# Attention scores by head and segment on tiles of 64 rows, keys without zero padding, moves by half, and a new order of sums and normalisation on GpSimd

## The chip, the cores and the metric

The kernel runs on one core of a Trainium2 chip. The metric is the device time in microseconds. TensorE is called PE here, its weight loads PEld, VectorE DVE, ScalarE ACT, GpSimd POOL, and SP is SyncE, whose queue issues all DMAs of this kernel.

## What is computed

One transformer layer on x of shape (4, 1024, 128), post-norm. Attention has 16 heads of 64 dimensions in segments of 64 tokens; each segment sees itself causally and 16 learned memory keys and values per head. A gated sum over 8 experts follows.

```python
xn = rmsnorm(x, norm_w);  q, k, v = split(xn @ w_qkv);  q, k = rope(q), rope(k)
k_s = concat(pm_k, k per segment);  v_s = concat(pm_v, v per segment)     # 16 + 64 keys
attn = softmax(where(allowed, q_s @ k_s.T * 64**-0.5, min))
x1 = layernorm(x + (attn @ v_s) @ w_out + b_out)
w = softmax(x1 @ gate_w + gate_b);  w = w * (w >= 0.1);  w = w / (sum(w) or 1)
out = layernorm(x1 + sum over e of w[:, e] * (x1 @ expert_w[e] + expert_b[e]))
```

## The kernel before

**Tiling.** There are 8 groups (g), each of 128 token positions of all four batch rows, so 512 tokens (`GTOK`). A group has 8 steps (u = 0 to 7): step u takes half `h = u // 4` of the heads (8 heads, four pairs c) of batch row `t = u % 4`. Every engine runs the same list of steps, `run(engine, step)`, from g = -1, which only fills the pipeline; groups 2 to 6 (3 to 6 on DVE) are a loop in hardware. In step n = 8g + u the engines work on different jobs: PE forms the scores of n, transposes the probabilities of n - 1, projects out n - 3, attends n - 2, runs half an expert row of the group before, and projects job n + 6 of the queries and keys (`LEAD_QK`); the rotary embedding is applied to job n + 5 (`LEAD_ROPE`).

**Rotary jobs.** A group has 8 projection jobs i, four for each half h; `kind(i)` is even for a query job, odd for a key job, and `kind(i) // 2` selects four heads. The columns of the weights are ordered so that a projection writes the even elements of four heads (32 rows each) to bank eo = 0 and the odd elements to eo = 1. DVE forms four products from them (`rope`, L813, two in part 0, two in part 1), POOL subtracts one pair (even half, L484) and adds the other (odd half, L485) into `roped`, and `add_done` counts the job once. SP then issues the moves (`moves`, L254, issued at L378): a query job 4 DMAs of 64 rows, two per half, a key job 8 of 32 rows. In `qT` and `kbd` rows 0 to 63 hold the even elements of a pair of heads, rows 64 to 127 the odd ones.

**Scores.** `kbd` holds the keys of two heads of a pair side by side, 80 columns each, block-diagonal: where the rows of one head meet the columns of the other there are zeros, cleared once (`k_cleared`: POOL's memset of `kbd[0]`, L455, and ACT's copy into `kbd[1]`, L582). A score matmul (L1068) has 128 rows, 64 queries and 160 key columns; there are 8 in a step, after two matmuls that write the mask. A matmul of type f32 shows as two records. Bank `c // 2` of `ps_s` holds head pairs c. `place_pm` (L507) lays the memory keys into every segment.

**Per step after the scores.** DVE takes the row maxima (L833), ACT eight exponentials with row sums (L570), DVE the reciprocals `rden` (L872), POOL normalises (`normalize`, L416 and L418), PE transposes (L1014), ACT copies (L517, L519), PE attends (L1039) and ACT copies the output (L525). The next step's scores wait for `exp_done`.

**Order on POOL and SP.** From group 1 on POOL normalises, then (where due) forms `rstd1` or `rstd2`, then both rotary sums, then adds experts; in group 0 both sums stand ahead of the normalisation. In u = 1 the RMS normalisation of the next x_in (L445 to L451) stands ahead of all that, in u = 6 the residual bias (L462). SP works in program order: in u = 0 and 3 the loads for the next group (x_in, cos and sin), then the wait for `add_done` and the moves of the step's job, then a store if one is due. `roped` has four buffers, `prod` two.

**Start.** In g = -1 ACT copies five halves of the first four jobs itself (`COPIED_FIRST`, L609), SP moves the others. The first scores wait for both.

Of the kernel before, what the change touches and what calls it, by code (L numbers as in the profile page):

```python
# [8 lines left out]
ALU = mybir.AluOpType  # L9
# [3 lines left out]
P = 128  # L13
# [17 lines left out]
Q_MOVES, K_MOVES = 4, 8  # L31
# [3 lines left out]
COPIED_FIRST = ((0, 0), (0, 1), (2, 1), (3, 0), (3, 1))  # L35
# [3 lines left out]
def post_norm_layer(nc, x, norm_w, wqk, wv, pmk, pmv, w_out, gate_w, expert_w, row_bias, expert_bias, cos, sin, mask,  # L39
                    ident, ident_bf, pick, out):  # L40
    ctx = ExitStack()
    with ctx:
# [22 lines left out]
        pmk_sb = sb("pmk_sb", [P, 2 * CH, 2, PM])  # L65
# [27 lines left out]
        kbd = [sb(f"kbd{h}", [P, CH, 2, TILES * SEGS, KEYS]) for h in range(2)]  # L93
# [56 lines left out]
        k_cleared = [sem(f"k_cleared{h}") for h in range(2)]  # L150
# [32 lines left out]
        add_done = sem("add_done")  # L183
# [70 lines left out]
        def moves(i, eo):  # L254

            h, c0 = i // 4, 2 * (kind(i) // 2)
            here = roped[:, i % ROPED, eo, :]
            if kind(i) % 2 == 0:
                return [(qT[h][64 * eo:64 * eo + 64, c0 + c, :], here[64 * c:64 * c + 64, :]) for c in range(2)]
            rows = [64 * eo + 32 * (head % 2) for head in range(4)]  # L260
            return [(kbd[h][row:row + 32, c0 + head // 2, head % 2, :, 0:SEG],
                     here[32 * head:32 * head + 32, :].rearrange("p (s k) -> p s k", k=SEG))
                    for head, row in enumerate(rows)]
# [5 lines left out]
        def placed(i, groups):  # L269

            return 16 * ((K_MOVES if kind(i) % 2 else Q_MOVES) * groups
                         - sum(len(moves(i, eo)) for eo in range(2) if (i, eo) in COPIED_FIRST))

# [41 lines left out]
        def _(sp):  # L315
# [29 lines left out]
            def step(g, u):  # L345
                n = 8 * g + u
                if u in (0, 3) and inside(g + 1, GROUPS):
                    h = u // 3
                    span = rows(g + 1)
                    wait(sp, rope_done, 2 * (8 * g + 4 * h + 4))  # L350
                    if u == 0 and not at(g, u, -1, 0):
                        wait(sp, xn_done, JOBS * (g + 1))
                        sp.dma_start(x_in[:, :, :], x[:, span, :].rearrange("b p d -> p b d")).then_inc(x_loaded, 16)
                    for i, table in enumerate((cos, sin)):
                        sp.dma_start(angle[h][:, i, :], table[:, span]).then_inc(angle_loaded[h], 16)
                if at(g, u, -1, 0):
# [40 lines left out]
        def _(pool):  # L397
# [42 lines left out]
            def step(g, u):  # L440
# [13 lines left out]
                if at(g, u, -1, 1):  # L454
                    pool.memset(kbd[0][:, :, :, :, :], 0.0).then_inc(k_cleared[0], 1)  # L455
# [8 lines left out]
                starting = isinstance(g, int) and g < 1  # L464
                if inside(n) and not starting:
                    normalize(n, u % 2)
                if pair(g, u, AT_R1):
# [3 lines left out]
                m = n + LEAD_ROPE  # L471
                if inside(m):

                    i = (u + LEAD_ROPE) % JOBS
                    r = i % 2
                    before = (i - ROPED) % JOBS
                    q = i % ROPED
                    groups = g + 2 if ROPED <= i < LEAD_ROPE else g + 1
                    wait(pool, moved[before], placed(before, groups))
                    for eo in range(2):  # L480
                        if isinstance(m, int) and copied_first(m - ROPED, eo):
                            pool.wait_ge(moved_first, COPIED_FIRST.index((m - ROPED, eo)) + 1)
                    pool.wait_ge(rope_done, 2 * (m + 1))
                    pool.tensor_tensor(roped[:, q, 0, :], prod[:, r, 0, :], prod[:, r, 1, :], ALU.subtract)  # L484
                    pool.tensor_tensor(roped[:, q, 1, :], prod[:, r, 2, :], prod[:, r, 3, :], ALU.add  # L485
                                       ).then_inc(add_done, 1)
                if inside(n) and starting:
                    normalize(n, u % 2)
# [17 lines left out]
        def _(act):  # L506
            def place_pm(h):  # L507

                nc.scalar.copy(kbd[h][:, :, :, :, SEG:KEYS].rearrange("p c h s k -> p (c h) s k"),
                               pmk_sb[:, CH * h:CH * h + CH, :, :].rearrange("p c h k -> p (c h) k").unsqueeze(2)  # L510
                               .to_broadcast([P, 2 * CH, TILES * SEGS, PM])).then_inc(pm_placed, 1)
# [28 lines left out]
            def step(g, u):  # L540
# [10 lines left out]
                if at(g, u, -1, 2):  # L551
# [7 lines left out]
                    act.wait_ge(ld["pmk"], 16)  # L559
                    for h in (1, 0):  # L560
                        act.wait_ge(k_cleared[h], 1)
                        place_pm(h)
                if inside(n - 1):
                    copy_probs(n - 1, (u - 1) % JOBS)
                if inside(n):
# [3 lines left out]
                    for i in range(HALF):  # L569
                        last = nc.scalar.activation(prob[:, r, i, :], score[:, i // 4, i % 4, :], ACT.Exp,  # L570
                                                    bias=neg_max[:, r, i:i + 1], accum_out=den[:, r, i:i + 1])
# [7 lines left out]
                if at(g, u, -1, 0):  # L579
                    act.wait_ge(const_set, 4)  # L580
                    cleared = kbd[1][:, :, :, :, :].rearrange("p c h s k -> p (c h s k)")
                    nc.scalar.copy(cleared, zero[:, 0:1].to_broadcast([P, CH * 2 * TILES * SEGS * KEYS])  # L582
                                   ).then_inc(k_cleared[1], 1)
# [19 lines left out]
                for eo in range(2):  # L603
                    if copied_first(m, eo):
                        act.wait_ge(add_done, m + 1)
                        if kind(m) % 2:
                            act.wait_ge(k_cleared[0], 1)
# [13 lines left out]
        def _(dve):  # L621
# [176 lines left out]
            def rope(g, u, part):  # L798
# [6 lines left out]
                if part == 0:  # L805
# [3 lines left out]
                    wait(dve, add_done, m - 1)  # L809
                bank = qk_bank(m)  # L810
                dve.wait_ge(qk_ready[part], m + 1)
                for k, trig in ((0, 0), (2, 1)) if part == 0 else ((1, 1), (3, 0)):
# [3 lines left out]
                        angle[h][:, trig, :].unsqueeze(1).to_broadcast([P, TILES, P]), ALU.mult)  # L816
                last.then_inc(rope_done, 1)

            def step(g, u):
# [10 lines left out]
                if inside(n):  # L830
                    r = u % 2
                    dve.wait_ge(s_ready, n + 1)
                    nc.vector.tensor_reduce(neg_max[:, r, :].rearrange("p (b i) -> p b i", b=2), score, AX.X,  # L833
# [111 lines left out]
        def _(pe):  # L945
# [99 lines left out]
            def step(g, u):  # L1045
# [3 lines left out]
                if inside(n):  # L1049
# [195 lines left out]
```

## Time and profile before

| | |
|---|---|
| median of three runs | 582.56 us (582.41 to 585.0) |
| the profiled execution | 581.74 us, span of the trace 579.9 us |
| busy share of the span | PE 89%, PEld 71%, DVE 69%, ACT 66%, POOL 63% |
| chain that ended last, by engine | PE 53%, DVE 13%, ACT 12%, issue 7%, POOL 6%, DMA 4%, SP's queue 3% |
| DMA | 44.70 MB, mean busy share of the engines 30% |

The busy share is a mean over a start (until the first scores at 42.77 us), a first group, six middle groups of about 64 us each and a last group with a tail without scores. PE's records are pipelined, so its busy time is no measure of its peak. The chain's shares tell who was on the path; what an edit on that path is worth has to be read in the stretch in which it lies.

### The profile page before, as it was taken

The numbers are of one execution on the slowest core, as the hardware profiler recorded it, in microseconds if no ns is written. First come the engines' busy times: TensorE is split into PE (matmuls) and PEld (weight loads), VectorE is DVE, ScalarE is ACT, GpSimd is POOL, SyncE is SP. The second block draws the span as 40 slices with busy tenths as digits, with TensorE's granted clock in tenths as the row PEclk, the third lists the DMA queues.
The fourth block names the chain that finished last, engine by engine and source line by source line (L and its number), as shares of the span: only waits on it lengthen the run. The fifth ranks groups of instructions, "written<-read, shape, count | busy, mean of one in ns | idle before, by whom it ended". The sixth has DMA issues, their size and how long they took to land.

```text
span 579.9 us, 15713 instructions
## 1 busy us (share of the span) xinstructions
PE 518.5 (89%) x5168; PEld 412.5 (71%) x5168; DVE 401.2 (69%) x950; ACT 381.4 (66%) x1644; POOL 365.9 (63%) x458
## 2 busy tenths in 40 slices
PE   0767888999999999999999999999999999989872
PEld 0535666768888878787787878787887888767661
DVE  4954588756777767776868677686866677654476
ACT  6386766777767766866677666776676767656310
POOL 4544656575658666757767576856777575755434
PEclk9997999999999999999999999999999999999987
DMA  7041633224232423332342413342323423130000
GB/s 210 0 118 38 150 85 84 64 71 106 67 83 74 105 70 83 89 93 62 81 99 68 113 45 76 97 108 52 96 69 81 99 59 95 47 94 10 12 1 27
DMA packets 99624, 44.70 MB, mean 77 GB/s; under 512 B 72224, under 2 KB 91296, under 8 KB 99584
## 3 DMA queue, kind: packets, MB, share of 16 engines
q1 hardware_dynamic: 99584, 44.20, 30.3%
q8 instruction: 21, 0.34, 0.3%
q14 instruction: 19, 0.16, 0.1%
HBM read 9.83 MB, written 2.10 MB: 21 GB/s over the span
## 4 chain that ended last, share of the span: by engine, by line
PE 53%; DVE 13%; ACT 12%; issue 7%; POOL 6%; DMA 4%; SPq 3%; POOLq 0%; DVEq 0%; ACTq 0%
PE ps_s L1068 9%; ACT prob L570 6%; PE ps_o L1039 5%; PE ps_p L1029 5%; PE ps_qk L969 4%; DVE prod L813 4%; PE ps_t L1014 4%; PE ps_qk L971 3%; PE ps_qk L970 3%; DVE x L699 3%; SPq L378 2%; PE ps_qk L1000 2%; ACT values L590 2%; DMA x_in<-in_x 2%; PE ps_s L1063 2%
## 5 line engine op out<-in xcount | busy, mean ns | idle before, releaser
L813 DVE TENSOR_TENSOR prod<-ps_qk,angle 128x512 f32<-128x512 f32 x248 | 155.8, 679 | 10.5 <-PE ps_qk L971 8.6
L570 ACT ACTIVATE prob<-ps_s,neg_max 128x80 f32<-128x80 f32 x512 | 160.3, 356 | 2.0 <-DVE neg_max L833 2.0
L416 POOL TENSOR_TENSOR prob_seg<-prob,rden 128x512 f32<-128x512 f32 x64 | 66.8, 1043 | 141.2 <-DVE rden L872 141.2
L570 ACT ACTIVATION_READ_ACCUMULATOR prob<-ps_s,neg_max 128x1 f32 x512 | 121.0, 236 | 0.0
L590 ACT COPY values<-ps_v 64x256 f32<-64x256 f32 x256 | 94.0, 367 | 40.1 <-PE ps_v L957 36.7
L833 DVE TENSOR_REDUCE neg_max<-ps_s 128x8 f32<-128x640 f32 x64 | 52.5, 821 | 84.2 <-PE ps_s L1068 84.2
L484 POOL TENSOR_TENSOR roped<-prod 128x512 f32<-128x512 f32 x64 | 83.5, 1304 | 33.2 <-DVE prod L813 32.9
L517 ACT COPY probT_seg<-ps_t 128x512 f32<-128x512 f32 x64 | 37.5, 586 | 101.6 <-PE ps_v L1018 101.4
L1068 PE MATMUL ps_s<-kbd,qT 128*64 128x160 f32 x1024 | 84.8, 308 | 0.0
L485 POOL TENSOR_TENSOR roped<-prod 128x512 f32<-128x512 f32 x64 | 84.4, 1319 | 0.0
L1068 PEld LDWEIGHTS ps_s<-kbd,qT 128*64 128x64 f32 x1024 | 65.5, 138 | 13.8 <-issue 13.6
L1039 PE MATMUL ps_o<-probT_seg,values 64*64 64x64 f32 x2048 | 73.5, 221 | 0.0
L1039 PEld LDWEIGHTS ps_o<-probT_seg,values 64*64 64x64 f32 x2048 | 64.7, 134 | 7.8 <-issue 0.2
L1029 PE MATMUL ps_p<-wout_sb,outT 128*128 128x128 f32 x512 | 67.6, 275 | 0.0
L969 PE MATMUL ps_qk<-xT_hi,wqk_hi 128*128 128x512 f32 x124 | 55.4, 447 | 12.9 <-DVE xT_lo L826 5.6
L1029 PEld LDWEIGHTS ps_p<-wout_sb,outT 128*128 128x128 f32 x512 | 62.3, 192 | 0.0
L971 PE MATMUL ps_qk<-xT_hi,wqk_lo 128*128 128x512 f32 x124 | 49.9, 402 | 0.0
L1014 PE MATMUL ps_t<-ident_sb,prob_seg 128*128 128x128 f32 x256 | 41.9, 286 | 8.8 <-POOL prob_pm L418 8.8
L970 PE MATMUL ps_qk<-xT_lo,wqk_hi 128*128 128x512 f32 x124 | 49.6, 400 | 0.0
L525 ACT COPY outT<-ps_o 128x512 f32<-128x512 f32 x64 | 40.3, 630 | 6.5 <-PE ps_o L1039 6.5
L969 PEld LDWEIGHTS ps_qk<-xT_hi,wqk_hi 128*128 128x128 f32 x124 | 23.7, 191 | 28.4 <-DVE prod L813 7.4
L1014 PEld LDWEIGHTS ps_t<-ident_sb,prob_seg 128*128 128x128 f32 x256 | 26.9, 140 | 23.7 <-POOL prob_pm L418 11.8
(119 smaller groups left out, 942.0 us busy)
## 6 DMA issues: line engine op xcount, KB each, us to landing
kbd<-roped SPq DMA_DIRECT2D x252, 64.0 KB, 2.1
qT<-roped SPq DMA_DIRECT2D x120, 128.0 KB, 2.3
x_in<-in_x SPq DMA_DIRECT2D x8, 256.0 KB, 2.9
x_res<-in_x SPq DMA_DIRECT2D x8, 256.0 KB, 2.8
out_dram<-r_x SPq DMA_DIRECT2D x16, 128.0 KB, 1.9
angle<-in_cos SPq DMA_DIRECT2D x16, 64.0 KB, 2.4
angle<-in_sin SPq DMA_DIRECT2D x16, 64.0 KB, 2.4
qT<-in_wqk SPq DMA_DIRECT2D x2, 256.0 KB, 5.4
```

The lines of the kernel that those rows point to most:

```text
L484: pool.tensor_tensor(roped[:, q, 0, :], prod[:, r, 0, :], prod[:, r, 1, :], ALU.subtract)
L485: pool.tensor_tensor(roped[:, q, 1, :], prod[:, r, 2, :], prod[:, r, 3, :], ALU.add).then_inc(add_done, 1)
L570: last = nc.scalar.activation(prob[:, r, i, :], score[:, i // 4, i % 4, :], ACT.Exp, bias=neg_max[:, r, i:i + 1], accum_out=den[:, r, i:i ...
L590: last = nc.scalar.copy(values[DH * hp:DH * hp + DH, (u + LEAD_QK) % JOBS, s, :, :].rearrange("p c d -> p (c d)"), ps_v[SEG * s:SEG * s + ...
L813: last = nc.vector.tensor_tensor(prod[:, r, k, :].rearrange("p (t q) -> p t q", q=P), bank[:, part, :].rearrange("p (t q) -> p t q", q=P), ...
L969: mm(bank[:, eo, :], wqk_hi[:, w, :], xT_hi[:, :], start=True, stop=False)
L970: mm(bank[:, eo, :], wqk_hi[:, w, :], xT_lo[:, :], start=False, stop=False)
L971: mm(bank[:, eo, :], wqk_lo[:, w, :], xT_hi[:, :], start=False, stop=True).then_inc(qk_ready[eo], 1)
L1014: nc.tensor.transpose(ps_t[:, 0, P * c:P * c + P], prob_seg[:, r, 2 * c:2 * c + 2, :].rearrange("p a k -> p (a k)"), ident_sb[:, :])
L1029: last = mm(dst, outT[:, i % 2, c, :], wout_sb[:, CH * h + c, :], start=False, stop=h == 1 and c == CH - 1, skip_group_check=True)
L1039: last = mm(ps_o[rows, 0, P * c + SEG * s:P * c + SEG * s + SEG], values[rows, i, s, c, :], probT_seg[rows, i % 2, c, SEG * s:SEG * s + SE ...
L1068: last = mm(ps_s[SEG * s:SEG * s + SEG, c // 2, 2 * KEYS * (c % 2):2 * KEYS * (c % 2 + 1)], qT[h][:, c, tok:tok + SEG], kbd[h][:, c, :, t ...
```

## The change

- A score matmul takes one head: 64 rows, 64 queries, 80 key columns; 16 in a step instead of 8. `qT` and `kT` hold the 64 elements of one head of a pair in rows 0 to 63 (even elements in 0 to 31, odd ones in 32 to 63), the other head in rows 64 to 127. The scores of a pair's first heads go to one bank of `ps_s`, those of the second heads to the other; the exponentials and the maxima index accordingly.
- `kbd` becomes `kT` without the zero blocks; both clears and `k_cleared` go, `place_pm` writes half as much, and the memory keys are loaded by four DMAs.
- Query jobs have 8 moves of 32 rows as key jobs have. `add_done` becomes a pair: SP waits for the even sum, issues the even moves, then waits for the odd sum. DVE signals its third product (`sin_done`).
- POOL forms the even sum, normalises, forms the odd sum, then rstd1 and rstd2, in all groups.
- ACT copies one half job at the start, (3, 1), instead of five.

```diff
-Q_MOVES, K_MOVES = 4, 8
+MOVES = 8
-COPIED_FIRST = ((0, 0), (0, 1), (2, 1), (3, 0), (3, 1))
+COPIED_FIRST = ((3, 1),)
...
-        kbd = [sb(f"kbd{h}", [P, CH, 2, TILES * SEGS, KEYS]) for h in range(2)]
+        kT = [sb(f"kT{h}", [P, CH, TILES * SEGS, KEYS]) for h in range(2)]
...
-            here = roped[:, i % ROPED, eo, :]
-            if kind(i) % 2 == 0:
-                return [(qT[h][64 * eo:64 * eo + 64, c0 + c, :], here[64 * c:64 * c + 64, :]) for c in range(2)]
-            rows = [64 * eo + 32 * (head % 2) for head in range(4)]
...
+            pairs = []
+            for head in range(4):
+                row, c = 64 * (head % 2) + 32 * eo, c0 + head // 2
+                here = roped[32 * head:32 * head + 32, i % ROPED, eo, :]
+                if kind(i) % 2:
+                    pairs.append((kT[h][row:row + 32, c, :, 0:SEG], here.rearrange("p (s k) -> p s k", k=SEG)))
+                else:
+                    pairs.append((qT[h][row:row + 32, c, :], here))
+            return pairs
...
-                sp.dma_start(pmk_sb[:, :, :, :].rearrange("p a b c -> p (a b c)"), pmk).then_inc(ld["pmk"], 16)
+                for eo in range(2):
+                    for hp in range(2):
+                        heads = pmk[64 * eo + 32 * hp:64 * eo + 32 * hp + 32, :].rearrange(
+                            "p (a b c) -> p a b c", b=2, c=PM)
+                        row = 64 * hp + 32 * eo
+                        sp.dma_start(pmk_sb[row:row + 32, :, :], heads[:, :, hp, :]).then_inc(ld["pmk"], 16)
...
-                    if at(g, u, -1, 4) or at(g, u, 0, 0):
-                        sp.wait_ge(k_cleared[h], 1)
-                    sp.wait_ge(add_done, m + 1)
                     for eo in range(2):
+                        sp.wait_ge(add_done[eo], m + 1)
                         if not copied_first(m, eo):
...
-                if at(g, u, -1, 1):
-                    pool.memset(kbd[0][:, :, :, :, :], 0.0).then_inc(k_cleared[0], 1)
...
-                starting = isinstance(g, int) and g < 1
-                if inside(n) and not starting:
+                    pool.wait_ge(sin_done, m + 1)
+                    pool.tensor_tensor(roped[:, q, 0, :], prod[:, r, 0, :], prod[:, r, 1, :], ALU.subtract
+                                       ).then_inc(add_done[0], 1)
+                if inside(n):
                     normalize(n, u % 2)
+                if inside(m):
+                    pool.wait_ge(rope_done, 2 * (m + 1))
+                    pool.tensor_tensor(roped[:, q, 1, :], prod[:, r, 2, :], prod[:, r, 3, :], ALU.add
+                                       ).then_inc(add_done[1], 1)
                 if pair(g, u, AT_R1):
                     rstd1(*pair(g, u, AT_R1))
...
-                if at(g, u, -1, 0):
-                    act.wait_ge(const_set, 4)
-                    cleared = kbd[1][:, :, :, :, :].rearrange("p c h s k -> p (c h s k)")
...
-                            tok = t * P + SEG * s
-                            last = mm(ps_s[SEG * s:SEG * s + SEG, c // 2, 2 * KEYS * (c % 2):2 * KEYS * (c % 2 + 1)],
-                                      qT[h][:, c, tok:tok + SEG], kbd[h][:, c, :, t * SEGS + s, :], start=False,
-                                      stop=True, skip_group_check=True)
+                            for hp in range(2):
+                                rows, cols = slice(DH * hp, DH * hp + DH), slice(SEG * s, SEG * s + SEG)
+                                tok = t * P + SEG * s
+                                last = mm(score[cols, hp, c, :], qT[h][rows, c, tok:tok + SEG],
+                                          kT[h][rows, c, t * SEGS + s, :], start=False, stop=True,
+                                          skip_group_check=True)
```

## Rows read from the trace of the kernel before

**Rows 1.** The page, busy time of the engines, and PE's clock in 40 slices.
```profile
PE 518.5 (89%) x5168; PEld 412.5 (71%) x5168; DVE 401.2 (69%) x950; ACT 381.4 (66%) x1644; POOL 365.9 (63%) x458
...
PEclk9997999999999999999999999999999999999987
```

**Rows 2.** Windows, a middle group and the last: busy us (records) by engine, clock.
```profile
287.60:351.70 64.10, 63.14 (x646) 50.82 (x648) 46.81 (x116) 45.36 (x203) 44.30 (x57) 1.00 0.33 82
479.80:544.00 64.20, 59.57 (x675) 48.10 (x675) 38.11 (x110) 39.77 (x193) 36.49 (x52) 1.00 0.22 54
```

**Rows 3.** Waits of PE, 223.5 to 479.9 us: total, times, longest.
```profile
PE ps_qk L969 <- DVE z L769: 2.0, 4, 0.6
```

**Rows 4.** The chain in order of time, 280 to 304 us: start, us, what.
```profile
281.60 0.89 PE ps_p L1029 x8
282.50 1.08 PE ps_o L1039 x32
...
287.59 1.24 PE ps_s L1068 x16
...
300.26 2.84 DMA x_in<-in_x
```

**Rows 5.** Timelines of PE, cut at 287.53, 287.86 and 282.44 us: records begun.
```profile
287.52 0.36 PE L1068 MATMUL ps_s<-kbd,qT 128*64 128x160 f32 x2
...
287.52 0.63 PE L1068 MATMUL ps_s<-kbd,qT 128*64 128x160 f32 x6
...
282.43 0.27 PE L1039 MATMUL ps_o<-probT_seg,values 64*64 64x64 f32 x2
```

**Rows 6.** Timeline of one step (u = 7): start, us, operation [idle before, releaser].
```profile
288.76 0.66 PE L1014 MATMUL ps_t<-ident_sb,prob_seg 128*128 128x128 f32 x4
...
289.99 2.47 DVE L813 TENSOR_TENSOR prod<-ps_qk,angle 128x512 f32<-128x512 f32 x4
290.04 0.27 ACT L519 COPY probT_pm<-ps_v 128x128 f32<-128x128 f32 x1
...
292.83 0.20 DVE L872 RECIPROCAL rden<-den 128x8 f32<-128x8 f32 x1 [0.37 <-ACT prob L570]
...
293.20 1.04 POOL L416 TENSOR_TENSOR prob_seg<-prob,rden 128x512 f32<-128x512 f32 x1 [4.29 <-DVE rden L872]
...
294.20 0.40 POOL L418 TENSOR_TENSOR prob_pm<-prob,rden 128x128 f32<-128x128 f32 x1
...
295.52 0.66 PE L1014 MATMUL ps_t<-ident_sb,prob_seg 128*128 128x128 f32 x4
...
295.79 1.28 POOL L485 TENSOR_TENSOR roped<-prod 128x512 f32<-128x512 f32 x1
```

**Rows 7.** The start: timeline, and one row by tile (min/median/max ns).
```profile
2.04 4.46 ACT L582 COPY kbd<-zero 128x5120 f32<-128x5120 f32 x1
...
11.18 4.36 POOL L455 MEMSET kbd<- 128x5120 f32 x1
...
18.09 0.79 PE L969 MATMUL ps_qk<-xT_hi,wqk_hi 128*128 128x512 f32 x1 [5.62 <-DVE xT_lo L826]
...
39.59 2.51 ACT L609 COPY qT<-roped 64x512 f32<-64x512 f32 x4
...
42.77 2.40 PE L1068 MATMUL ps_s<-kbd,qT 128*64 128x160 f32 x16
...
L637 DVE CAST wqk_hi<-qT x4: 427/912/6382, 7.9 to 35.2; 128x512 fp32r<-128x512 f32 x4
```

**Rows 8.** Waits of PE in the first group, 42 to 108 us.
```profile
PE ps_t L1014 <- POOL prob_pm L418: 8.1, 6, 2.5
```

**Rows 9.** Line 378 (the moves): SP's time for an issue in ns, landing in us.
```profile
L378 SPq DMA_DIRECT2D kbd<-roped x252: 585/611/1643, 28.6 to 509.9; - x126
L378 SPq DMA_DIRECT2D qT<-roped x120: 461/597/1463, 36.6 to 514.3; - x120
...
DMA to landing us min/median/max: 2.0/2.1/4.6
```

More of the change, by code:

```diff
@@ L64, in post_norm_layer @@
         norm_sb = sb("norm_sb", [P, 1])
-        pmk_sb = sb("pmk_sb", [P, 2 * CH, 2, PM])
+        pmk_sb = sb("pmk_sb", [P, 2 * CH, PM])
         pmv_sb = sb("pmv_sb", [P, 2 * CH, 2 * PM])
@@ L149, in post_norm_layer @@
                                           "mask", "ident", "identb", "pick", "row_bias", "exp_bias")}
-        k_cleared = [sem(f"k_cleared{h}") for h in range(2)]
         pm_placed = sem("pm_placed")
@@ L182, in post_norm_layer @@
         rope_done = sem("rope_done")
-        add_done = sem("add_done")
+        sin_done = sem("sin_done")
+        add_done = [sem(f"add_done{eo}") for eo in range(2)]
         moved = [sem(f"moved{i}") for i in range(JOBS)]
@@ L256, in moves @@
             h, c0 = i // 4, 2 * (kind(i) // 2)
-            here = roped[:, i % ROPED, eo, :]
-            if kind(i) % 2 == 0:
-                return [(qT[h][64 * eo:64 * eo + 64, c0 + c, :], here[64 * c:64 * c + 64, :]) for c in range(2)]
-            rows = [64 * eo + 32 * (head % 2) for head in range(4)]
-            return [(kbd[h][row:row + 32, c0 + head // 2, head % 2, :, 0:SEG],
-                     here[32 * head:32 * head + 32, :].rearrange("p (s k) -> p s k", k=SEG))
-                    for head, row in enumerate(rows)]
+            pairs = []
[7 more added lines that the diff above has]
+            return pairs
         def copied_first(m, eo):
@@ L269, in placed @@
         def placed(i, groups):
-            return 16 * ((K_MOVES if kind(i) % 2 else Q_MOVES) * groups
+            return 16 * (MOVES * groups
                          - sum(len(moves(i, eo)) for eo in range(2) if (i, eo) in COPIED_FIRST))
@@ L463, in step @@
                         [P, TILES, DIM]), ALU.add).then_inc(xres_biased, 1)
-                starting = isinstance(g, int) and g < 1
-                if inside(n) and not starting:
+                m = n + LEAD_ROPE
+                i = (u + LEAD_ROPE) % JOBS
+                if inside(m):
+                    r, q = i % 2, i % ROPED
+                    before = (i - ROPED) % JOBS
+                    groups = g + 2 if ROPED <= i < LEAD_ROPE else g + 1
+                    wait(pool, moved[before], placed(before, groups))
+                    for eo in range(2):
+                        if copied_first(m - ROPED, eo):
+                            pool.wait_ge(moved_first, COPIED_FIRST.index((m - ROPED, eo)) + 1)
+                    pool.wait_ge(sin_done, m + 1)
+                    pool.tensor_tensor(roped[:, q, 0, :], prod[:, r, 0, :], prod[:, r, 1, :], ALU.subtract
+                                       ).then_inc(add_done[0], 1)
+                if inside(n):
                     normalize(n, u % 2)
+                if inside(m):
+                    pool.wait_ge(rope_done, 2 * (m + 1))
+                    pool.tensor_tensor(roped[:, q, 1, :], prod[:, r, 2, :], prod[:, r, 3, :], ALU.add
+                                       ).then_inc(add_done[1], 1)
                 if pair(g, u, AT_R1):
@@ L470, in step @@
                     rstd2(*pair(g, u, AT_R2))
[L471 to L488, printed above, removed]
                 if half(g, u) and half(g, u)[1] % 2:
@@ L507, in place_pm @@
             def place_pm(h):
-                nc.scalar.copy(kbd[h][:, :, :, :, SEG:KEYS].rearrange("p c h s k -> p (c h) s k"),
-                               pmk_sb[:, CH * h:CH * h + CH, :, :].rearrange("p c h k -> p (c h) k").unsqueeze(2)
-                               .to_broadcast([P, 2 * CH, TILES * SEGS, PM])).then_inc(pm_placed, 1)
+                nc.scalar.copy(kT[h][:, :, :, SEG:KEYS], pmk_sb[:, CH * h:CH * h + CH, :].unsqueeze(2)
+                               .to_broadcast([P, CH, TILES * SEGS, PM])).then_inc(pm_placed, 1)
             def copy_probs(n, i):
@@ L558, in step @@
                     nc.scalar.copy(flat_hi, wv_raw).then_inc(wv_rounded, 1)
-                    act.wait_ge(ld["pmk"], 16)
-                    for h in (1, 0):
-                        act.wait_ge(k_cleared[h], 1)
+                    act.wait_ge(ld["pmk"], 64)
+                    for h in range(2):
                         place_pm(h)
@@ L569, in step @@
                     for i in range(HALF):
-                        last = nc.scalar.activation(prob[:, r, i, :], score[:, i // 4, i % 4, :], ACT.Exp,
+                        last = nc.scalar.activation(prob[:, r, i, :], score[:, i % 2, i // 2, :], ACT.Exp,
                                                     bias=neg_max[:, r, i:i + 1], accum_out=den[:, r, i:i + 1])
@@ L578, in step @@
                     copy_output(n - 2, u % 2)
-                if at(g, u, -1, 0):
-                    act.wait_ge(const_set, 4)
-                    cleared = kbd[1][:, :, :, :, :].rearrange("p c h s k -> p (c h s k)")
-                    nc.scalar.copy(cleared, zero[:, 0:1].to_broadcast([P, CH * 2 * TILES * SEGS * KEYS])
-                                   ).then_inc(k_cleared[1], 1)
                 v = n + LEAD_QK
@@ L604, in step @@
                     if copied_first(m, eo):
-                        act.wait_ge(add_done, m + 1)
-                        if kind(m) % 2:
-                            act.wait_ge(k_cleared[0], 1)
+                        act.wait_ge(add_done[eo], m + 1)
                         for dst, src in moves(m, eo):
@@ L808, in rope @@
                         dve.wait_ge(angle_loaded[h], 32 * (group + 1))
-                    wait(dve, add_done, m - 1)
+                    wait(dve, add_done[1], m - 1)
                 bank = qk_bank(m)
@@ L816, in rope @@
                         angle[h][:, trig, :].unsqueeze(1).to_broadcast([P, TILES, P]), ALU.mult)
+                    if k == 1:
+                        last.then_inc(sin_done, 1)
                 last.then_inc(rope_done, 1)
@@ L832, in step @@
                     dve.wait_ge(s_ready, n + 1)
-                    nc.vector.tensor_reduce(neg_max[:, r, :].rearrange("p (b i) -> p b i", b=2), score, AX.X,
+                    nc.vector.tensor_reduce(neg_max[:, r, :].rearrange("p (i b) -> p b i", b=2), score, AX.X,
                                             ALU.max, negate=True).then_inc(max_done, 1)
```

## The prediction

> **What bounds the kernel now.** I read first the page's busy line with the slices, then the windows by group of 64 us, then the waits of PE, then the chain in order of time. PE is busy in 89% of the span and its clock stays at the full 2.4 GHz through the middle [rows 1]. The mean hides three parts. In the six middle groups PE is busy 63.14 of 64.10 us while DVE, ACT and POOL stand at 44 to 47 [rows 2]: PE is the bound there, and the next engine would allow 47 if it never waited. What PE does wait for is small: the largest wait is 2.0 us in four such groups, for DVE's weighing of the experts [rows 3]. Before about 100 us, and from 500 us on, PE waits for others, so there chains count, not PE's work. One chain leaves PE in every middle group: the odd sum on POOL, SP's moves, then the load of the next x_in (300.26), which SP issues only behind those moves [rows 4].
>
> **The score block on PE.** This is the largest term. Today a step has 16 records of 128 rows by 64 columns of the array, 160 keys wide (half of them zero padding), and the block takes 1.24 us up to the next operation. Records that use the whole array cost 0.89 us for eight of 128 columns, so 0.87 ns a column [rows 4]. Records on half the columns begin in twos: two have begun 20 ns into the block, six after 0.34 us [rows 5]. So I read the 16 records as 8 rounds of two side by side: 8 x 160 x 0.87 ns = 1.11 us, and 0.13 is left for start and drain. The attention-times-values block, 32 records of 64x64 on the two diagonal quarters, also begins in twos [rows 5]: 16 x 64 x 0.87 ns = 0.89 of its 1.08 us, 0.19 left.
>
> After the change there are 32 records, 80 wide, which go round all four quarters. The rows show two quarters of different rows and columns side by side, and two column halves over the same rows; they do not show two row halves over the same columns. If all four run at once, 8 rounds x 80 x 0.87 ns = 0.56 us plus 0.13 to 0.19 gives about 0.72. If only two run at once, 16 rounds give 1.11 plus 0.16, so 1.27, no gain. If none overlap, 32 x 70 ns give 2.23 plus 0.16, so 2.4. I take four at once, as each kind of neighbour that the rows do show was independent, and the two row halves write different banks: **0.52 us less a step**. The ends 0.72 and 2.4 stay for the range.
>
> A rule of the skill speaks for a smaller gain. The Trainium skill, "TensorE: Matmul & The Clock Gate", section "Wait — 56ns, not 53.3ns?", says that the starts of matmuls never come closer than about 25 ns; by that 32 records cost at least 0.80 us and the block 0.94, 0.3 saved instead of 0.52. The rows with two starts inside 20 ns speak against it for different tiles.
>
> **POOL's order.** Rows 6 show a step. After neg_max the four products take 2.47 us; rden follows at 292.83 when the exponentials are done; POOL has stood idle for 4.29 us, then normalises (1.04 and 0.40), then forms both sums (1.28 for one). The new even sum needs three products. They end near 291.85, the sum near 293.15, and normalisation, which could start at 293.20, starts there or up to 0.3 later: its cover is POOL's idle time, and the cost without that cover is 1.28. Where POOL has x_in to normalise or the residual bias to add before it, I estimate up to 1.0. Behind the normalisation wait PE's transposes: normalised at 294.60, wanted at 295.52 [rows 6], 0.92 to spare. The score at the head of this step gets 0.52 faster for both sides, but the next score, which stands between, also shrinks by 0.52, so some 0.1 to 0.4 is left: the tightest steps may wait a few tenths. The odd sum ends 1.28 earlier, unless the even sum pushes it. rstd1 and rstd2 now stand behind the odd sum; DVE's layernorm may wait some tenths once a group. I put these new waits at **1.0 us a group**, bounds 0 and 3.
>
> **Moves.** A q job has 8 moves of 32 rows instead of 4 of 64. SP needs about 0.60 us an issue, and a move lands in 2.1 us [rows 9]. The even four now leave while POOL normalises, and four remain behind the odd sum, as many as a q job has now, half as many as a k job. So x_in behind them (issue to landing 2.84 us, [rows 4]) goes out about 1.2 us earlier: the squares, and with them the exponentials of that step, come earlier, and PE's wait for the experts' weighing (up to 0.6 a group, [rows 3]) should go: **-0.5 a group**. SP's added issues, 16 a group, are 10 us in 60, in time in which SP waits for POOL. SP's new wait for the even sum holds nothing: the odd moves, x_in and the stores stood behind the later wait already. If that cover fails, the first score of a half waits for its last moves, 0.6 us for each issue late.
>
> **Start.** ACT's clear of kbd[1] (4.46 us ahead of the squares) and POOL's memset of kbd[0] (4.36) go. Of the four casts of 128x512 by DVE the shortest took 0.43 us, and the one during the memset 6.38 [rows 7]; it stood ahead of xT_lo and so of the first projection at 18.09. The Trainium skill, "SBUF — State Buffer", calls the port pair of VectorE and GpSimd an exclusive lock, held for a whole instruction; the two rows agree, and the remaining memset of bias_rows still blocks for its own short time. Of the 5.95 us the cast can give back I leave one to that memset and put the first projection at 13, so the first products at 15: about 5 us earlier. But ACT now copies one half job instead of five (12 copies of 0.62 us become 4), so SP issues 28 moves before the first scores where it issued 12. Three products of 0.62 and a sum of 1.28 end near 18.3; 28 x 0.65 us (0.61, [rows 9], and the gap) is 18.2, the last lands 1.5 after that: 38.0, the mask 0.5, first scores at 38.5 instead of 42.77 [rows 7]. Four small loads of pmk instead of one cost SP 1.3 us ahead of wqk23, which is not yet wanted. **Start -4.3**, bounds -1.5 (if the products come 2.8 later) and -6.
>
> **First group** (42.8 to 105). Here POOL forms both sums ahead of the normalisation and PE waits for that, 8.1 us in six waits [rows 8]. Now only the even sum stands ahead, -1.28 where POOL is late. But the odd half's moves, which the score of the second half needs, now go behind the normalisation. I take 2.5 us from seven scores (some hidden), 1.0 from the first, which ran at 1.2 GHz (2.40 us, [rows 7]), and 3.0 from POOL: **-6.5**, bounds -3 and -10.
>
> **Middle groups**, six of eight steps: 48 x 0.52 = -25.0; x_in -3.0; new waits +6.0: **-22.0**. **Last group**: PE is busy 59.57 of 64.20 [rows 2], and as the projections run out the step becomes a loop of score, maximum, exponential and normalisation: of 8 x 0.52 I take **-3.0**. The tail is untouched. The sum is -35.8. The profiled execution took 581.74 us (span 579.9), 0.8 below the median of 582.56, so it gives 545.9, and on the scale of the median 546.8: **547**, its own range 540 to 554.
>
> **Rivals.** (1) *The quarters do not all overlap.* For it: no row shows two row halves over the same columns. Two at a time keep PE at 1.27, and only the start, the first group's POOL part and a little remain, -11: 572. A pace of the attention block (1.08 for 32 records) saves 0.16 x 56 = 9 more: 563. With the skill's 25 ns it would be about 555. (2) *The handover becomes the bound.* PE shrinks, but there is a loop: from the copies' end (290.31), where the exponentials start, to the end of the normalisation (294.60) is 4.29 us, and from the transposes' start (288.76) to the copies' end 1.55 [rows 6], 5.84 in all and 6.2 with the even sum in front, while the mean step would be 7.5 and the shortest (6.77 from one mask to the next, my estimate from the transposes' starts 288.76 and 295.52) 6.25. If normalisation comes 0.3 to 0.5 late in every step, or the moves come late twice a group, 56 x 0.25 = 14 us return: 561. For it: the other engines at 75% with in-order queues; against it: the mean step has 1.3 to spare. (3) *Slower*: if the two row halves over the same columns take turns and the column halves too, the block is 2.4 us, +1.15 in 56 steps, 64, less 11 from the rest: 635. It decides from a block of 1.44 us (1.24 + 11/56). Against it: both existing blocks run in twos.
>
> **Chances.** Forecast (540 to 554) 0.56, rival 2 (554 to 568) 0.19, rival 1 (554 to 575) 0.15, better than 540 0.04, no change because gains and new waits cancel 0.02, slower 0.04. About 0.5% is what a measurement can tell from no change. Faster 0.94, same 0.02, slower 0.04. The range 537 to 569 leaves out some 0.04 below and 0.12 above.
>
> **What would show it.** In the new trace the score block should last 0.70 to 0.80 us in the chain, with four records begun within 30 ns; middle groups 59 to 61 us; DVE's cast at the start 0.4; first scores near 38.5; the even sum ending within 0.3 us of rden; x_in 1 us earlier against the odd sum. A block of 1.1 or more makes rival 1 true; a short block with groups over 62 us and waits of the transposes for prob_pm makes rival 2 true.

## The result and the profile after

The changed kernel takes **565.14 us** (median of four runs, 564.31 to 567.33) against 582.93 of the kernel before in the same job: ratio 0.9694, 95% interval 0.9658 to 0.9731. That is faster, but by 17.8 us where the forecast said 36: outside its own range (540 to 554) and inside the wide one (537 to 569). The profiled execution has a span of 565.5 us.

The page of the kernel after: busy time, PE's clock in 40 slices, and the DMA queue that loads PE's code (packets, MB, share).

```profile
PE 494.9 (88%) x6192; PEld 398.4 (70%) x6192; DVE 383.6 (68%) x950; ACT 372.1 (66%) x1635; POOL 358.8 (63%) x457
...
PEclk9979998999999997999989997999979999989986
...
q8 instruction: 61, 1.00, 0.8%
```

PE did lose 23.6 us of busy time against [rows 1]. But its clock now has dents in the middle, where it had none, and 61 packets of code were loaded. In the kernel before the same line read 21 packets.

Windows of the kernel after: the six middle groups as one stretch (from the first scores of the second group to those of the last), one middle group, and the last.

```profile
96.30:473.33 377.03, 356.48 (x4614) 292.00 (x4613) 264.49 (x668) 273.82 (x1221) 259.62 (x323) 0.96 0.33 85
281.47:346.49 65.02, 60.71 (x774) 49.77 (x773) 44.92 (x115) 45.58 (x203) 44.53 (x56) 0.95 0.32 82
472.70:537.00 64.30, 56.47 (x821) 46.18 (x819) 36.45 (x114) 37.81 (x178) 36.99 (x56) 0.97 0.18 45
```

The middle group answers to [rows 2]: 65.0 us where it was 64.1, although PE is busy 2.4 us less in it. The same stretch of six groups took 381.10 us before (105.40 to 486.50). So the middle gained 4.1 us, where 22.0 were forecast. The waits of PE over the whole span say what stands there (total, times, longest):

```profile
PE ps_s L1058 <- issue: 9.0, 4, 2.5
...
PE ps_s L1065 <- issue: 7.2, 4, 2.6
PE ps_t L1009 <- POOL prob_pm L423: 7.2, 8, 1.7
PE ps_s L1058 <- DMA qT<-roped: 6.6, 3, 4.4
...
PE ps_qk L964 <- DVE z L762: 2.1, 5, 0.9
```

Two of the four largest are waits for nothing that the profile shows, four times each. L1058 is the mask in front of the scores, L1065 the scores. The chain in order of time (start, us, what) shows one of the four places:

```profile
206.97 0.71 PE ps_s L1065 x32
...
212.75 0.24 PE ps_qk L966
212.98 2.04 issue
215.02 0.39 PE ps_s L1058 x2
215.41 0.30 PE ps_s L1065 x8
215.71 2.64 issue
218.35 1.08 PE ps_s L1065 x24
219.43 1.04 PE ps_t L1009 x4
```

In a quiet step the score block takes 0.71 us. At 212.98 PE has issued the last product of u = 7 and stops for 2.04 us; it begins u = 0 of the next group, and stops again for 2.64 in the middle of the score block. What follows runs slower: four transposes take 1.04 us instead of 0.59. Windows of the same run, ahead of the stop and behind it, give the granted clock (third number from the end):

```profile
206.90:212.90 6.00, 6.00 (x90) 5.04 (x89) 5.18 (x13) 4.28 (x21) 2.53 (x3) 1.00 0.29 72
...
218.35:222.00 3.65, 3.65 (x34) 3.19 (x35) 0.82 (x1) 1.20 (x6) 0.00 (x0) 0.50 0.45 128
```

2.4 GHz before, 1.2 GHz behind. The other three places are at 278, 343 and 408 us. They are the four jumps from the end of PE's loop (groups 2 to 6) back to its head. The two steps around a jump take 20.5 us, and 13.9 where there is no jump, so one jump costs 6.6 us and the four **26 us**. The stops themselves are 16.2 us of that (9.0 and 7.2); most of the rest is work at the lower clock (experiment 1).

The start of the kernel after: DVE's casts by tile (min/median/max ns), the first projection, and the end of the chain that leads to the first scores.

```profile
L630 DVE CAST wqk_hi<-qT x4: 426/427/428, 9.4 to 31.1; 128x512 fp32r<-128x512 f32 x4
```

```profile
12.89 0.80 PE L964 MATMUL ps_qk<-xT_hi,wqk_hi 128*128 128x512 f32 x1 [2.90 <-DVE xT_lo L821]
```

```profile
34.82 0.59 SPq L383
...
35.46 2.01 DMA qT<-roped
...
38.29 1.32 PE ps_s L1065 x32
```

The first scores come at 38.22 (38.5 was forecast; the chain counts them from the end of the mask, 38.29): SP's issues of 0.59 us stand one behind the other from 18.0 on, and the last move lands in 2.01.

### The profile page after: what moved, and what is told of

Read it like the earlier page. It is cut to its first block, busy times and chain, and to the rows that moved or that the text cites. A ratio compares the mean times of both kernels' runs of the same rounds, so it can differ in the third digit from the quotient of the medians.

```text
span 565.5 us, 17907 instructions
## 1 busy us (share of the span) xinstructions
PE 494.9 (88%) x6192; PEld 398.4 (70%) x6192; DVE 383.6 (68%) x950; ACT 372.1 (66%) x1635; POOL 358.8 (63%) x457
## 4 chain that ended last, share of the span: by engine, by line
PE 62%; DVE 10%; POOL 9%; issue 8%; ACT 6%; DMA 3%; SPq 2%; POOLq 0%; DVEq 0%; ACTq 0%
PE ps_o L1034 8%; PE ps_p L1024 7%; PE ps_s L1065 7%; PE ps_t L1009 5%; PE ps_qk L964 5%; PE ps_qk L966 4%; PE ps_qk L965 4%; DVE prod L806 4%; ACT prob L570 3%; PE ps_s L1058 2%; PE ps_p L1021 2%; PE ps_qk L995 2%; POOL roped L485 2%; PE ps_v L952 2%; PE ps_v L950 2%
## 5 line engine op out<-in xcount | busy, mean ns | idle before, releaser
L479 POOL TENSOR_TENSOR roped<-prod 128x512 f32<-128x512 f32 x64 | 82.3, 1286 | 135.9 <-DVE prod L806 135.8
L485 POOL TENSOR_TENSOR roped<-prod 128x512 f32<-128x512 f32 x64 | 82.5, 1290 | 0.0
L1024 PE MATMUL ps_p<-wout_sb,outT 128*128 128x128 f32 x512 | 69.1, 279 | 0.0
L1024 PEld LDWEIGHTS ps_p<-wout_sb,outT 128*128 128x128 f32 x512 | 64.2, 197 | 0.0
L1065 PE MATMUL ps_s<-kT,qT 64*64 64x80 f32 x2048 | 54.5, 246 | 7.2 <-issue 7.2
L1065 PEld LDWEIGHTS ps_s<-kT,qT 64*64 64x64 f32 x2048 | 42.8, 140 | 22.3 <-issue 22.3
L1009 PE MATMUL ps_t<-ident_sb,prob_seg 128*128 128x128 f32 x256 | 44.5, 299 | 7.2 <-POOL prob_pm L423 7.2
L1058 PE MATMUL ps_s<-mask_sb,identb_sb 128*128 128x256 bf16 x128 | 25.9, 285 | 15.7 <-issue 9.0
```

Of the source, the lines that this page charges most:

```text
L1009: nc.tensor.transpose(ps_t[:, 0, P * c:P * c + P], prob_seg[:, r, 2 * c:2 * c + 2, :].rearrange("p a k -> p (a k)"), ident_sb[:, :])
L1024: last = mm(dst, outT[:, i % 2, c, :], wout_sb[:, CH * h + c, :], start=False, stop=h == 1 and c == CH - 1, skip_group_check=True)
L1065: last = mm(score[cols, hp, c, :], qT[h][rows, c, tok:tok + SEG], kT[h][rows, c, t * SEGS + s, :], start=False, stop=True, skip_group_chec ...
```

## The experiments

**Theory A**: PE's loop body no longer stays where PE keeps its code. It has 774 matmul records a group where it had 646 ([rows 2], windows above), each with its own weight load. Counted in the program, the body grew from 1387 to 1641 instructions, and the whole body is loaded anew in every turn of the loop; after the jump PE waits for it. **Theory B** (rival 2): the handover, with POOL's new order and SP's eight moves a job, became the bound and the stops only show it. **Theory C** (rival 1): the quarters of the array are slower than assumed.

**1. The changed kernel with PE's loop written out.** The eight groups stand one behind the other in PE's program; the other engines keep their loops.

```
-            run(pe, step)
+            run(pe, step, GROUPS - 1)
```

> The changed kernel with the program of PE alone written out for all groups, without the hardware loop over groups 2 to 6; the other engines keep theirs. In the changed kernel the groups that end at a back edge of PE's loop take 6.6 us more over steps 7 and 0 (20.5 instead of 13.9), four times. Theory A (PE's loop body has become too long for its instruction buffer and is fetched again at each back edge): the four stalls go, 565 less 4 x 6.6 gives 539 to 543, and the packets of the instruction queue fall at the places of the back edges. Theory B (the stall is a wait on data at the head of the half, for the last moves or the late normalisation, made by the new order): nothing changes, 563 to 567.

540.97 us, ratio 0.9281 (0.9248 to 0.9313). Windows of the six middle groups and of one, and the code queue: first the page of this run, then one turn of the loop in the changed kernel (212 to 278 us).

```profile
95.57:447.53 351.96, 346.41 (x4614) 284.99 (x4613) 264.79 (x668) 273.52 (x1221) 261.46 (x325) 1.00 0.35 91
269.91:329.14 59.23, 58.17 (x773) 48.06 (x773) 44.96 (x115) 45.47 (x204) 44.65 (x57) 1.00 0.35 90
```

```profile
q8 instruction: 50, 0.82, 0.7%
```

```profile
q8 instruction: 9, 0.15, 0.9%
```

The stops are gone and the clock is full; over the whole span PE's busy time falls from 494.9 to 484.2 us. PE is busy 58.17 of 59.23 us: it is the bound, so B does not hold here, and experiment 5 answers C. Its code still has to be loaded, 18 packets in three groups (211 to 388 us), but along a straight program that costs nothing that the trace shows. The loop of the changed kernel loads 9 packets in every turn, so its whole body and more; that of the kernel before loads none between 230 and 485 us.

**2. The kernel before with PE's loop written out**, by the same edit.

> The kernel before with PE's program written out in the same way. Theory A: its loop body fits, its back edges cost nothing, so 582 within 2 us. Theory B says the same. If it is faster by more than 1%, writing out is worth something by itself and the first run does not tell the theories apart.

585.88 us, ratio 1.0039 (1.0007 to 1.007), a little above the expected 580 to 584. Writing out is worth nothing by itself; the 24 us of experiment 1 belong to something in the changed body, and the next two runs test its length.

**3 and 4. The kernel before with a longer loop body**: waits that are already satisfied, at two places of each step of the loop, 16 at each for a body of 1515 instructions and 32 (shown) for one of 1643 (two waits make one instruction), and not one matmul more.

```
+                if not isinstance(g, int):
+                    for _ in range(32):
+                        pe.wait_ge(ld["ident"], 16)
```

> The kernel before with 64 more waits of PE a step inside the loop, all on a semaphore that is long set; they fall into 32 instructions a step, 256 a group, which makes the loop body as long (some 1640 instructions) as the changed kernel's. Scores, moves and order stay. Theory A: four stalls of 5 to 7 us at the back edges appear, 602 to 610, with instruction packets there. Theory B: no such stall, 582 to 586. If the waits themselves cost PE time, it is spread over all steps of the loop and not at the back edges.

> As the run before with half as many waits, 128 instructions a group, a body of some 1515. Theory A with a limit of whole blocks of 256 instructions: either nothing (582 to 584) or the full stalls (602 to 610), and not half of them. Theory B: 582 to 584.

The body of 1643 took 659.75 us, that of 1515 took 588.21 (one run each). Waits of PE from 225 to 480 us with 1643, and the code queues with 1643 and with 1515:

```profile
PE ps_s L1063 <- issue: 5.8, 3, 2.0
PE ps_s L1068 <- issue: 4.5, 3, 1.5
```

```profile
q8 instruction: 58, 0.95, 0.6%
```

```profile
q8 instruction: 21, 0.34, 0.3%
```

With 1643 the kernel before stops at the same two places, mask and scores behind a jump, 2.0 and 1.5 us, and 37 packets more are loaded; the two steps around a jump take 23.6 us in the mean of four, and 18.07 without one: 5.5 a jump, 22 in all. With 1515 nothing of it is there; its 5 us above the kernel before are 1 us in each turn. The other 54 us of the long one lie in all steps of the loop. I take them for the price of the waits themselves, which the expectation had too low: in the trace the 16 instructions at each place stand 0.106 us apart, 1.7 us together, and PE stops for 1.2 us behind some of them. No run separates this. The limit lies between 1515 and 1641 instructions.

**5. Scores by row half.** Experiment 1 with the loops exchanged, so that only the two column halves run side by side.

```
-                    for c in range(CH):
-                        for s in range(SEGS):
-                            for hp in range(2):
+                    for hp in range(2):
+                        for c in range(CH):
+                            for s in range(SEGS):
```

> The changed kernel with PE's loop written out (541 us), and the score's 32 products in another order: all of the first row half, then all of the second, so that only the two column halves stand side by side at any time. If the score block is short because four quarters run at once, the block goes from 0.71 back to about 1.27 us and the kernel to 541 + 56 x 0.55 = about 570, less what the last group hides, so 565 to 572. If the block is short because a narrower key (80 columns, no zero padding) is enough by itself, the block stays near 0.7 and the time at 541.

555.29 us, ratio 0.9525 (0.9499 to 0.955), +14.3 against experiment 1. Chain (one record of the block is missing in the trace), and the windows of a middle group:

```profile
294.70 1.04 PE ps_s L1066 x31
```

```profile
278.23:339.44 61.21, 60.99 (x773) 50.60 (x772) 45.93 (x115) 45.60 (x204) 44.55 (x57) 1.00 0.34 87
```

Four quarters at once are real: the block goes from 0.71 to 1.04 us. But two at a time are 1.04, not the 1.27 of the prediction: 65 ns for a round of 80 columns, start and drain included. The expectation went by 1.27 too, so the time missed its 565 to 572. The half without padding is worth 0.20 us a step, the four quarters 0.33. In 56 steps that would be 18.5 us; part is hidden, as PE's waits for the experts' weighing in the middle groups (3.6 us in experiment 1) are gone.

**6. POOL in its old order** (normalisation, rstd, both sums), otherwise experiment 1; SP still sends the even moves behind the even sum.

```
+                if inside(n) and not starting:
+                    normalize(n, u % 2)
                 ...
-                    pool.wait_ge(sin_done, m + 1)
+                    pool.wait_ge(rope_done, 2 * (m + 1))
                     pool.tensor_tensor(roped[:, q, 0, :], ...).then_inc(add_done[0], 1)
-                if inside(n):
-                    normalize(n, u % 2)
```

> The changed kernel with PE's loop written out (541 us), but POOL in the order of the kernel before: normalisation, rstd, then both sums, and in the first groups both sums, then normalisation; so the even moves leave with the odd ones too. If the prediction's terms hold, the first group gives back 3 us, the x_in chain 3 us, and the start about 1 us, while the new waits that the prediction charged with 6 us go: between 541 and 548. If the order is the source of what the middle groups gained above the score block (4.2 us), about 546 to 549. If the order is worth nothing, 541; if the even sum in front of the normalisation costs PE something in each step, below 540.

**7. Both halves of the moves behind the odd sum**, with POOL's new order, otherwise experiment 1.

```
+                    sp.wait_ge(add_done[1], m + 1)
                     for eo in range(2):
-                        sp.wait_ge(add_done[eo], m + 1)
```

> The changed kernel with PE's loop written out (541 us); POOL's order is the new one, but SP starts both halves of the moves only behind the odd sum, so eight issues of about 0.6 us stand there in each step. If the moves by half carry the x_in gain and the end of the start, the first scores come 1 to 2 us later, x_in 2.4 us later in each group, and the kernel takes 545 to 550. If SP's time is cover enough, 541 to 543 and only the start shifts.

Both expectations were far too low: the old order took **582.44 us** (ratio 0.9988, 0.9966 to 1.001), the late moves **578.56 us** (0.9928, 0.9900 to 0.9956). Either one gives back nearly the whole gain of 42 us. Waits of PE over the span, first with the old order, then with the late moves:

```profile
PE ps_s L1060 <- DMA qT<-roped: 19.9, 14, 6.3
...
PE ps_qk L966 <- DVE z L764: 9.1, 5, 2.1
```

```profile
PE ps_s L1059 <- DMA qT<-roped: 31.0, 16, 6.7
...
PE ps_qk L965 <- DVE z L763: 7.1, 5, 2.1
```

In experiment 1 the same rows read 5.0 us in 3 waits and 3.6 in 5. With the old order PE's busy time also rises, from 484.2 to 495.3 us, as the granted clock of the run is 0.958 instead of 0.970. The kernel before, in the same order, waited only 0.4 us for moves in its six middle groups, where this run waits 10.3; it had four moves a query job and longer steps, and no run tells which of the two made the difference. The chain with the late moves, at the first score of a half:

```profile
315.06 1.24 POOL roped L486
316.32 0.57 SPq L384
316.94 0.87 SPq L384
...
320.38 0.59 SPq L384
321.01 1.99 DMA qT<-roped
...
323.24 0.38 PE ps_s L1059 x2
```

Behind the odd sum (to 316.30) SP issues one move after the other to 320.97, the last lands at 323.00, and the mask in front of the scores begins at 323.24: 6.9 us from the sum to the mask, of which 4.7 are SP's issues. Only with the even half sent before does the odd half find an idle queue. The later x_in also shows: the wait for DVE's weighing, behind the squares and the exponentials, is up to 2.1 us instead of 1.1. And the granted clock of the six middle groups is 0.99 instead of 1.00; PE now stands before the scores twice a group.

**8. The changed kernel, its loop kept, with a shorter body.** It leaves out half of the products of attention and values, so its time is no gain to be had.

```
-                    for s in range(SEGS):
+                    for s in range(1):
                         for hp in range(2):
                             rows = slice(DH * hp, DH * hp + DH)
```

> The changed kernel with its loop, but with the products of attention and values only for the first 64 queries of each tile: half of them are left out, which takes 32 records a step out of PE's program: the loop body goes from 1641 to about 1385 instructions. If the body's length is what makes PE stop at the loop's end, the four stops (6.6 us each) go and the block is 0.5 us shorter in each step: 541 less about 20 to 27, so 512 to 522, with 21 to 25 packets of instructions. If the sort of the new instructions (quarters of the array) makes the stops, they stay: 538 to 548, with some 60 packets.

532.62 us (one run). The page's code queue, and the waits of PE from 150 to 430 us:

```profile
q8 instruction: 21, 0.34, 0.3%
```

```profile
PE ps_qk L964 <- DVE z L762: 6.4, 5, 1.4
PE ps_qk L995 <- DVE prod L806: 1.3, 5, 0.3
PE ps_t L1009 <- POOL prob_pm L423: 1.2, 5, 0.2
```

No stop at any jump and 21 packets: the tiles of 64 rows as such do not make them. The time missed the expected 512 to 522, since with half of the attention block gone PE waits for others: the chain that ended last is PE in only 28%, DVE in 22%, POOL in 15%. Rival 2 stands close behind PE.

**9. A clear put back at the start**, in experiment 1.

```
+                    for i in range(2):
+                        pool.memset(kT[0][:, :, :, :], 0.0).then_inc(k_cleared, 1)
```

> The changed kernel with PE's loop written out (541 us), with a clear put back at the place where the kernel before had it: POOL clears kT[0] twice, 128x2560 each, about the 4.36 us of the old 128x5120, and nothing else changes. If the cast of 6.38 us in the kernel before was long because of that clear, DVE's cast of 128x512 goes from 0.43 back to about 4 to 6.4 us, the first products start 2.5 to 5 us later than at 14.65, and as SP's 28 issues stand behind them the first scores come at 41 to 44 instead of 38.55: 543 to 546 us. If the cast was long for another reason, it stays at 0.43 and the first scores at 38.5.

545.09 us (one run), first scores at 42.24, as expected. Timeline of the start:

```profile
7.44 2.92 DVE L634 TENSOR_SCALAR qT<-qT,norm_sb 128x256 f32<-128x256 f32 x1 [7.44 <-DMA qT<-in_wqk]
7.98 4.55 POOL L465 MEMSET kT<- 128x2560 f32 x2
...
10.28 2.39 DVE L636 TENSOR_SCALAR qT<-qT,norm_sb 128x256 f32<-128x256 f32 x1
...
12.71 1.13 DVE L639 CAST wqk_hi<-qT 128x512 fp32r<-128x512 f32 x1
```

The cast of 4 to 6.4 us that was expected did not come, as the clear stands earlier here than in the kernel before (7.98, and 11.18 there). It meets two scalings instead, which take 2.92 and 2.39 us where they take 1.64 and 0.33 in experiment 1, and the small clear behind it meets the cast (1.13). The projection starts at 16.94 instead of 12.77. POOL's clear does hold up DVE.

**10. Three half jobs copied by ACT at the start**, in experiment 1: `COPIED_FIRST = ((2, 1), (3, 0), (3, 1))`.

> The changed kernel with PE's loop written out (541 us), but at the start ACT copies three half jobs (12 copies) instead of one (4), so SP issues 20 moves before the first scores instead of 28. If SP's issues set the first scores, as the prediction's start had it, they come 8 x 0.65 = 5.2 us earlier, at 33.3, and the kernel takes 536 to 538. If the copies (about 0.62 us each) or the first group's other chains stand there at once, the first scores come 0 to 3 us earlier and the kernel takes 539 to 542.

542.05 us (ratio 0.9283, 0.9245 to 0.9322), the same as experiment 1. Chain at the start:

```profile
38.22 0.61 ACT qT L603
38.84 0.62 ACT qT L603
...
40.19 1.32 PE ps_s L1066 x32
```

SP's eight issues are saved, but ACT's twelve copies, between which it also copies values, end at 39.46: the first scores come 1.6 us later, where both branches of the expectation had them earlier or unchanged. The start has two nearly equal ends.

## Why the prediction was right and wrong

Measured in the profiled executions from the first scores of one section to those of the next; the last group ends, and the tail begins, at the mask of its last step. The changed kernel's profiled execution was the slowest of its four, so the column adds up to 14.4 us and not to 17.8:

| term | forecast | changed kernel | PE's loop written out |
|---|---|---|---|
| start | -4.3 | -4.6 | -4.2 |
| first group | -6.5 | -4.6 | -5.6 |
| six middle groups | -22.0 | **-4.1** | -29.2 |
| last group | -3.0 | -0.7 | -2.7 |
| tail | 0 | -0.5 | +1.1 |

**The failed step** is the term "48 x 0.52 = -25.0; x_in -3.0; new waits +6.0: -22.0". It priced the 16 added score records of a step by their time on the array alone. It left out that they and their weight loads lengthen PE's looped program past what stays loaded. The bill is 26 us at four jumps, and nearly all of it falls in the middle groups: -4.1 with the loop, -29.2 with the loop written out. The sign of it was to be had: [rows 2] give the records of a group, the diff doubles those of the score, and each has its weight load; but no row of the kernel before shows such a stop, and I looked for no price that a number of instructions could have. None of the rivals held it. The time came out beside those of rivals 1 and 2 (563 and 561), by neither's mechanism, so it is luck that it lies within 537 to 569. With the loop written out the change takes 541 us, inside the forecast's own range.

The Trainium skill, "Runtime: NRT & Kernel Launch", section "Instruction fetch mechanics", says that a taken branch to code outside the current two-page window makes the engine wait until the page has been fetched, and that code comes in blocks of 16 KiB. The trace agrees on the blocks (1.00 MB in 61 packets) and on the stop (2.04 and 2.64 us). It differs on the window: bodies of 1387 and 1515 instructions jump back without a packet of PE's code (none between 230 and 485 us). The page gives TensorE room for 2048 instructions, and 1641 already failed here.

**The score block** was right: 0.71 us for 0.72, four records begun within 25 ns of its start. The bound for two at a time was too high (1.27 for 1.04). The 25 ns that the prediction cites from the Trainium skill ("TensorE: Matmul & The Clock Gate", section "Wait — 56ns, not 53.3ns?") did not hold across tiles: 32 records in 0.71 us, drain included, are 22 ns each.

**POOL's order and the moves by half** were right in sign, and their cover held, though not in full. In one step with the loop written out the even sum ends at 268.50, rden at 268.65 and normalisation starts at 268.83. Over the 48 middle steps the even sum ends up to 0.7 us behind rden, and normalisation starts 0.40 us behind it in the mean, where it was 0.16 and "up to 0.3 later" was forecast. But PE's transposes wait for it nowhere in these groups, and the +6.0 for new waits did not come. Nor did -3.0 from x_in: it goes out 6.1 us behind rden where it went 7.4 behind it [rows 4, 6], but still 3.1 behind the end of the odd sum (3.2 before), where the forecast had it 1 us earlier. PE's waits for the weighing in the middle groups are 3.6 us instead of 2.2, as PE itself got faster by 0.6 us a step. Together these two terms were forecast at +3.0; what is left of the middle groups beside the score block is -29.2 + 48 x 0.53 = -3.8, and no run divides it. What I under-priced by far is the cover. "If that cover fails, the first score of a half waits for its last moves, 0.6 us for each issue late" was true (experiment 7), but that is 16 waits and 31 us where experiment 1 has 3 and 5.0, then the later x_in and the clock, 38 us in all.

**The start** came out as forecast, and by the links that were named: cast 0.43, first projection 12.89 (13), first products 14.65 (15), 28 issues, 38.22 (38.5). The prediction's lock of VectorE and GpSimd, from the Trainium skill, "SBUF — State Buffer", section "SBUF: two separate sides", agrees with experiment 9: POOL's two clears run from 7.98 to 12.53, and DVE's two scalings end at 10.36 and 12.67, each just behind one of them.

Left open: the exact limit of the loop between 1515 and 1641 instructions and whether it counts anything else; why the tail is 1.1 us longer with the loop written out, and why the last group gains 0.7 us with the loop and 2.7 without; and how much of the gain of the first group belongs to POOL's order.

## What to carry to other kernels

Cutting a matmul into two tiles doubles its instructions, so beside PE's time count the instructions of its loop body; if more code packets are loaded than before and PE stops for "issue" behind a jump, write that engine's loop out. With that done, this change gives 541 us instead of 565. When a change makes transfers smaller, look for the queue that issues them: its issues one behind the other, from the last producer to the first consumer, are the price, and sending half of them earlier decided 38 of the 42 us here.

## What the hardware showed unasked

A looped body that is too long was loaded whole in every turn (9 packets, where a group of the program written out took 6), though it exceeded by at most 126 instructions one that was never loaded again. Three of the nine came within 8 us of the jump and the others 8 to 10 us apart; PE stopped only twice, behind the jump. Two row halves of the array over the same columns, with different banks, do run side by side: 1.04 us for two quarters at a time, 0.71 for four (both with start and drain), so not twice as fast.
